# One loop body per quad in place of two, a copied and pre-negated row maximum, and an output stored twice in place of a copy from memory to memory

## The chip, the cores and the metric

The kernel runs on one core of one Trainium2 chip. The metric is the device time of one execution in microseconds (us); the time of a kernel is the median of its runs.

## The reference

The input x is four images of 56 x 56 positions with 256 channels (T = 12544 tokens). Two layers follow each other; the first is a windowed attention, the second is cut here to what the change touches:

```python
# layer 1
t = _to_tokens(x)                                   # [4, 3136, 256]
t = t + attention(_ln_t(t))                         # 8 heads of 32, softmax over all 3136 keys
t = t + mixture(_ln_t(t))                           # 8 experts; each token goes to the expert with
                                                    # the largest gate value, CAP tokens per expert
```

In the mixture a token whose expert is already full adds nothing, so its output is t after the attention, unchanged.

## The kernel before

The kernel is a series of stages, each with its own tiles in on-chip memory and its own program for every engine (`STAGES`): `layer0_project`, `layer0_attend`, `layer0_output`, `layer1_attend`, `layer1_output`, `route`, `experts`. A stage begins when all engines have ended the one before it. What passes from stage to stage lies in scratch tensors in device memory; `t1` holds t after the attention.

**`layer1_attend`** treats a "quad" of four heads of one image at a time: QUADS = 8 of them. A quad has STEPS = 175 steps: 7 column groups of 448 queries (index j) times 25 tiles of 128 keys (index t). In each step TensorE makes four score products (L1387; one per head), ScalarE takes their exponential (L1524), GpSimd adds them in pairs (L1548), and TensorE multiplies by the values (L1340) and, for the softmax's sums, by ones (L1356, L1345). A softmax needs the largest score of each query ahead of time. So a second stream of products (L1314, at most six a step, spread over the quad by the list `PLAN`) goes through three PSUM banks, and VectorE reduces each product to one column of `tops` (L1418, counted by the semaphore `topped`). A group of queries for which all columns are there is a "batch"; there are 7 to a quad, 56 in all. At the end of a batch VectorE reduces `tops` to `top` (`negate`, L1426); one or more steps later TensorE transposes `top` into one of the three banks (`turn_maxima`, L1325); VectorE then writes the negative of the result, split in two parts that the products can hold exactly, to `negh` and `negl` (`split`, L1436 and L1437), reading the bank both times, and only then adds to `topped`. The sync engine (SP) sends both to scratch and back into two extra rows of the queries `qp` (`pass_neg`, L1201 to L1205). The semaphore `chain` counts the steps of `negate` and `split`; CHAIN is how many there are for one batch.

Quad 0 and quad 7 are written out. Quads 1 to 6 are in a loop on every engine whose body holds two quads, so it turns three times and jumps back twice (L1272, L1407, L1484, L1531, L1553).

**`layer1_output`** has 28 tiles of 448 tokens (index k). For each, SP loads the attention's result (L1607) and t (L1609) into ring buffers of four tiles, TensorE projects (L1657), VectorE adds (L1718), normalises (L1736) and leaves t in the tile `ts`, and SP stores `ts` to `t1` (L1614). SP's order is: `load(k + 3)`, then `store_t(k)`. `load(k + 3)` overwrites the buffer of tile k - 1, so SP first waits there until the store of tile k - 1 has landed (L1604; its wait is shown under L1605).

**`route`** finds each token's expert and slot on VectorE (L1844 to L1885), after which GpSimd scatters 112 lists of rows into a table (L1822). Meanwhile SP copies all of `t1` to the output, one transfer per image (L1810), since `experts` overwrites only those rows of the output whose token has a slot. SP waits for the four copies at the end of the stage.

Of the kernel before, what the change touches and what calls it, by code (L numbers as in the profile page):

```python
# [6 lines left out]
F32 = mybir.dt.float32  # L7
# [979 lines left out]
def layer1_attend(nc, A, S):  # L987
# [5 lines left out]
    with ExitStack() as ctx:  # L993
# [22 lines left out]
        vt = sb("vt", [128, KT, 128])  # L1016
        tops = sb("tops", [128, 16, NG])
        top = sb("top", [128, 16])
        negh = sb("negh", [16, 128], F32R)
        negl = sb("negl", [16, 128], F32R)  # L1020
        P = sb("P", [128, 2 * RING, 2, GW])
# [15 lines left out]
        inverted, divided = sem("inverted"), sem("divided")  # L1037
        stored = [sem("stored0"), sem("stored1")]
        steps = sem("steps")
        CHAIN = 3  # L1040
        KGROUPS = [(5 * u, min(5 * u + 5, KT)) for u in range(KT // 5)]
        k_loaded = [sem("k_loaded%d" % w) for w in range(3)]
        v_loaded = [sem("v_loaded%d" % w) for w in range(2)]
# [112 lines left out]
        def _(sp):  # L1156
# [112 lines left out]
                load_q(0, j)  # L1269
            pass_neg(0, 0)  # L1270
            quad(0, True, True)
            with sp.Fori(0, QUADS // 2 - 1) as i:  # L1272
                quad(2 * i + 1, False, True)
                quad(2 * i + 2, False, True)
            quad(QUADS - 1, False, False)
            sp.wait_ge(divided, QUADS * NG)
            sp.sem_inc(steps, 1)
# [6 lines left out]
        def _(pe):  # L1284
# [31 lines left out]
            def turn_maxima(q, batch, i):  # L1316

                count = 4 * (BATCH[batch % NG][1] - BATCH[batch % NG][0])
                if i is None:
                    bank = MAX  # L1320
                else:
                    bank = MAX + i % MAXES
                    pe.wait_ge(topped, FIRST_ENTRIES + q * ENTRIES + i - MAXES + 1)
                pe.wait_ge(chain, (q * NG + batch) * CHAIN + 2)
                pe.transpose(PS[0:count, bank, 0:128], top[:, 0:count], idn[:, :]).then_inc(keyed, 1)  # L1325

            def mix(q, n):
# [76 lines left out]
            pe.wait_ge(cleared, 2)  # L1404
            turn_maxima(0, 0, None)
            quad(0, True, True)
            with pe.Fori(0, QUADS // 2 - 1) as i:  # L1407
                quad(2 * i + 1, False, True)
                quad(2 * i + 2, False, True)
            quad(QUADS - 1, False, False)  # L1410

        @block.vector
        def _(dve):
            def maximum(place, unit, bank):
                batch, hh, t, k = unit
                slot = slot_of(batch, hh, t)
                dve.wait_ge(keyed, place + 1)
                dve.tensor_reduce(tops[0:rows_of(t), slot, k:k + 1], PS[0:rows_of(t), bank, 0:GW],  # L1418
                                  AX_X, ALU.max).then_inc(topped, 1)

            def negate(number, batch, place):

                ch = Count(dve, chain, number * CHAIN + 1)
                count = 4 * (BATCH[batch % NG][1] - BATCH[batch % NG][0])
                dve.wait_ge(topped, place + 1)
                ch.after(dve.tensor_reduce(top[:, 0:count], tops[:, 0:count, :], AX_X, ALU.max))  # L1426

            def split(number, batch, place, bank):

                ch = Count(dve, chain, number * CHAIN + 2)  # L1430
                count = 4 * (BATCH[batch % NG][1] - BATCH[batch % NG][0])
                turned = PS[0:count, bank, 0:128]
                dve.wait_ge(keyed, place + 1)
                dve.sem_inc(steps, 1)
                since(dve, neg_stored, number, 32, 0)
                ch.after(dve.tensor_scalar(negh[0:count, :], turned, -1.0, None, ALU.mult))  # L1436
                ch.after(dve.scalar_tensor_tensor(negl[0:count, :], turned, -1.0, negh[0:count, :].bitcast(F32),  # L1437
                                                  ALU.mult, ALU.subtract))
                dve.sem_inc(topped, 1)

            def invert(q, j, part):

                cols = slice(GW // 4 * part, GW // 4 * (part + 1))
                if part == 0:
                    dve.wait_ge(sums_taken, q * NG + j + 1)
                dve.reciprocal(sums[:, cols], sums[:, cols]).then_inc(inverted, 1)

            def divide(q, j):
                dve.wait_ge(taken, q * NG + j + 1)
                since(dve, stored[j % 2], q, 16 * ((NG + 1 - j % 2) // 2), 16 * (j // 2))  # L1450
                dve.wait_ge(inverted, q * (4 * NG) + 4 * (j + 1))
                dve.tensor_tensor(yo[:, j % 2, :], y[:, j % 2, :], sums[:, :], ALU.mult).then_inc(divided, 1)

            def quad(q, first, more):
                for n in range(STEPS):
                    for entry in kept(n, more):
                        place = FIRST_ENTRIES + q * ENTRIES + place_of(entry, more)
                        batch, bank = entry[1], MAX + place_of(entry, more) % MAXES
                        if entry[0] == "turn":
                            split(q * NG + batch, batch, place, bank)  # L1460
                        else:
                            maximum(place, entry[1:], bank)
                            if entry[1:] == UNITS[LAST_OF[batch]]:
                                negate(q * NG + batch, batch, place)
                    j = n // KT - 1
                    if j >= 0 or not first:
                        if 6 <= n % KT < 10:
                            invert(q if j >= 0 else q - 1, j % NG, n % KT - 6)
                        if n % KT == 10:
                            divide(q if j >= 0 else q - 1, j % NG)  # L1470
                if not more:
                    for part in range(4):
                        invert(q, NG - 1, part)
                    divide(q, NG - 1)

            dve.memset(tops[:, :, :], 0.0).then_inc(chain, 1)
            dve.wait_ge(chain, 1)
            dve.memset(ones[:, :], 1.0).then_inc(cleared, 1)
            for i in range(len(FIRST_UNITS)):
                maximum(i, FIRST_UNITS[i], i % FIRST_BANKS)  # L1480
            negate(0, 0, len(FIRST_UNITS) - 1)
            split(0, 0, FIRST_ENTRIES - 1, MAX)
            quad(0, True, True)
            with dve.Fori(0, QUADS // 2 - 1) as i:  # L1484
                quad(2 * i + 1, False, True)
                quad(2 * i + 2, False, True)
            quad(QUADS - 1, False, False)

        @block.scalar
        def _(act):  # L1490
# [37 lines left out]
                    take_sums(q, NG - 1)  # L1528

            quad(0, True, True)  # L1530
            with act.Fori(0, QUADS // 2 - 1) as i:  # L1531
                quad(2 * i + 1, False, True)
                quad(2 * i + 2, False, True)
            quad(QUADS - 1, False, False)

        @block.gpsimd
        def _(pool):
# [12 lines left out]

            pool.memset(kp[96:98, :, :].bitcast(F32), 1.0).then_inc(cleared, 1)
            quad(0)
            with pool.Fori(0, QUADS // 2 - 1) as i:  # L1553
                quad(2 * i + 1)
                quad(2 * i + 2)
            quad(QUADS - 1)


def layer1_output(nc, A, S):

    with ExitStack() as ctx:
# [37 lines left out]
        def _(sp):  # L1599
            def load(k):  # L1600
                b, g = divmod(k, NG)
                if k >= RL:
                    sp.wait_ge(made, 2 * (k - RL) + 2)
                    sp.wait_ge(t_stored[k % RT], 16 * (k // RT))  # L1604
                    sp.wait_ge(normed, 4 * (k - RT) + 4)  # L1605
                at = slice(GW * g, GW * g + GW)
                sp.dma_start(yT[:, k % RL, :, :], S["y1T"][2 * b:2 * b + 2, :, at].rearrange("c p n -> p c n"))\  # L1607
                  .then_inc(loaded[k % RL], 16)
                sp.dma_start(ts[:, k % RT, :, :], S["t0"][b, at, :].rearrange("(j p) c -> p j c", p=TT))\  # L1609
                  .then_inc(loaded[k % RL], 16)  # L1610

            def store_t(k):
                sp.wait_ge(summed, 2 * k + 2)
                sp.dma_start(S["t1"][GW * k:GW * k + GW, :].rearrange("(j p) c -> p j c", p=TT), ts[:, k % RT, :, :])\  # L1614
                  .then_inc(t_stored[k % RT], 16)

            for dst, src in ((idn[:, :], A["eye"][0:TT, 0:TT]),
                             (wo[:, :, :], A["w_out"].rearrange("(c p) n -> p c n", p=128)),
# [13 lines left out]
            sp.wait_ge(gate_read, G)  # L1632
            sp.dma_start(S["logits"], lg[:, :, :]).then_inc(logits_stored, 16)
            for k in range(RT):
                sp.wait_ge(t_stored[k], 16 * len(range(k, G, RT)))
            sp.wait_ge(zero_stored, 16)
            sp.wait_ge(logits_stored, 16)

# [120 lines left out]
def route(nc, A, S):  # L1759

    with ExitStack() as ctx:
# [28 lines left out]
        PS = ctx.enter_context(nc.psum_tensor("r_ps", [128, 4, 512], F32))  # L1790
        loaded, chain, told, counted, shifted = sem("loaded"), sem("chain"), sem("told"), sem("counted"), sem("shifted")
        exped, table_cleared, scattered = sem("exped"), sem("table_cleared"), sem("scattered")
        emptied, placed, out_copied = sem("emptied"), sem("placed"), sem("out_copied")
        block = ctx.enter_context(nc.Block())

        def over_experts(x):
# [6 lines left out]
        def _(sp):  # L1803
# [2 lines left out]
                sp.dma_start(dst, src).then_inc(loaded, 16)  # L1806
            sp.wait_ge(emptied, 2)
            sp.dma_start(S["table"].rearrange("(p a) b -> p a b", p=112), empty[:, :, :]).then_inc(table_cleared, 16)
            for b in range(B):
                sp.dma_start(A["out"][b].rearrange("(p r) c -> p (r c)", p=112),  # L1810
                             S["t1"][N * b:N * b + N, :].rearrange("(p r) c -> p (r c)", p=112)).then_inc(out_copied, 16)
            sp.wait_ge(table_cleared, 16)
            sp.wait_ge(out_copied, 16 * B)

        @block.gpsimd
        def _(pool):
# [520 lines left out]
```

## Time and profile before

| what | value |
|---|---|
| median of 3 runs | 7386.59 us (7377.3 to 7395.29) |
| the profiled execution, its own time | 7386.59 us |
| its span, first to last instruction | 7384.8 us |
| TensorE / VectorE / ScalarE / GpSimd busy | 93% / 73% / 55% / 50% |
| mean granted TensorE clock, share of full speed | 0.963 |

The span is 1.8 us short of the execution's time, and the profiled execution is the median one. The profile's page has the busy time of each engine and, in 40 slices, the clock that TensorE was granted. A row of the timeline is the start in us, the duration in us, the engine and line, and in brackets how long the engine was idle before it and what released it ("issue" is time in which it waited for nothing that the profile shows). PEld is TensorE's weight load, SPq the sync engine's queue of transfers.

### The profile page before, as it was taken

What the parts mean: (1) busy time and instruction counts of PE and PEld (TensorE: products, weight loads), DVE (VectorE), ACT (ScalarE), POOL (GpSimd) and SP (SyncE); (2) the same over time, 40 slices, a digit from 0 to 9 for tenths busy, and PEclk for the clock granted to TensorE, in tenths of its full rate; (3) what the DMA queues carried; (4) which work ended last, traced back from release to release, by engine and by line L of the source; (5) the groups of instructions that cost most, each with busy time, mean ns of one, the idle gap of its engine ahead of it and who ended that gap; (6) DMA issues with size and microseconds to landing.
All of it is one profiled execution on the core that took longest, in us unless ns stands there. A gap on an engine that the chain in (4) does not pass through costs nothing. (4 is left out here: it accounts for less than half of the span.)

```text
span 7384.8 us, 151886 instructions
## 1 busy us (share of the span) xinstructions
PE 6849.5 (93%) x47456; PEld 4249.4 (58%) x47456; DVE 5365.9 (73%) x12955; ACT 4035.2 (55%) x9389; POOL 3717.6 (50%) x2394
## 2 busy tenths in 40 slices
PE   8699998989999999999999999999999998439999
PEld 5477775655555555554554554554555545338888
DVE  5599995667767767776776776777777765438888
ACT  2499992215665665665665665665665663024444
POOL 5111102215665665665665665666666665455553
PEclk9799999979999999999999999999999999769999
DMA  8534326851021021011012012012011004512221
GB/s 245 131 73 91 70 65 213 255 163 25 13 59 33 13 54 39 12 46 45 15 42 48 15 37 53 12 37 56 12 31 43 5 5 131 158 44 60 64 59 31
DMA packets 385430, 480.29 MB, mean 65 GB/s; under 512 B 64064, under 2 KB 341810, under 8 KB 380663
## 3 DMA queue, kind: packets, MB, share of 16 engines
q1 hardware_dynamic: 361991, 429.57, 22.6%
q0 software_dynamic: 22640, 40.75, 1.9%
q8 instruction: 418, 6.85, 0.4%
q14 instruction: 381, 3.12, 0.1%
HBM read 301.23 MB, written 188.86 MB: 66 GB/s over the span
## 5 line engine op out<-in xcount | busy, mean ns | idle before, releaser
L1418 DVE TENSOR_REDUCE a_tops<-a_ps 128x1 f32<-128x448 f32 x5600 | 3087.3, 613 | 1160.4 <-PE a_ps L1314 1138.5
L1548 POOL TENSOR_TENSOR a_added<-a_P 128x896 f32<-128x896 f32 x1344 | 2800.2, 2103 | 1776.4 <-ACT a_P L1524 1776.4
L1524 ACT ACTIVATE a_P<-a_ps 128x448 f32<-128x448 f32 (+1 forms) x5600 | 2656.5, 547 | 1806.6 <-PE a_ps L1387 1784.2
L1387 PE MATMUL a_ps<-a_qp,a_kp 98*128 98x448 f32 (+1 forms) x5600 | 2187.4, 396 | 34.0 <-ACT a_P L1524 23.1
L1314 PE MATMUL a_ps<-a_kp,a_qp 96*128 96x448 f32 x4704 | 1744.9, 381 | 0.6
L1387 PEld LDWEIGHTS a_ps<-a_qp,a_kp 98*128 98x128 f32 (+1 forms) x5600 | 1038.9, 187 | 1178.8 <-ACT a_P L1524 579.7
L1340 PE MATMUL a_ps<-a_P,a_vt 128*32 128x448 f32 (+1 forms) x11200 | 1327.6, 546 | 0.0
L1314 PEld LDWEIGHTS a_ps<-a_kp,a_qp 96*128 96x128 f32 x4704 | 879.7, 187 | 234.7 <-DVE a_tops L1418 145.7
L1356 PE MATMUL a_ps<-a_added,a_ones 128*32 128x448 f32 x5376 | 645.2, 552 | 0.0
L1340 PEld LDWEIGHTS a_ps<-a_P,a_vt 128*32 128x32 f32 (+1 forms) x11200 | 289.2, 109 | 510.9 <-issue 379.1
L682 ACT ACTIVATE n_P<-n_sm,n_mx 112x280 f32<-112x280 f32 x896 | 468.1, 522 | 96.9 <-DVE n_mx L629 96.7
L582 PE MATMUL n_ps<-n_idn,n_P 112*98 112x112 f32 x2688 | 418.4, 266 | 5.8 <-DVE n_P L639 5.8
L579 PE MATMUL n_ps<-n_idn 112*112 112x112 f32 x1792 | 371.1, 290 | 35.3 <-ACT n_PTs L689 31.8
L689 ACT ACTIVATE n_PTs<-n_ps 98x336 f32<-98x336 f32 x896 | 391.2, 437 | 4.6 <-PE n_ps L582 4.1
L629 DVE CUSTOM_DVE_ANT_0 n_sm<-n_ps,n_bias 112x280 f32<-112x280 f32 x896 | 348.9, 445 | 61.7 <-PE n_ps L571 38.2
L546 POOL CAST n_qp<-n_qn 128x784 fp32r<-128x784 f32 x32 | 52.4, 1637 | 667.3 <-PE n_ps L571 335.6
L2132 ACT ACTIVATE e_h<-e_ps,e_b 128x512 f32<-128x512 f32 (+1 forms) x256 | 171.9, 671 | 338.1 <-PE e_ps L2092 313.3
L639 DVE TENSOR_SCALAR n_P<-n_P,n_rc 112x280 f32<-112x280 f32 x896 | 331.8, 413 | 16.0
L2105 PE MATMUL e_ps<-e_w2h,e_hTh 128*128 128x256 f32 (+1 forms) x1024 | 297.5, 291 | 38.3 <-DVE e_widest L2214 38.3
L579 PEld LDWEIGHTS n_ps<-n_idn 112*112 112x112 f32 x1792 | 253.5, 182 | 114.3 <-ACT n_PTs L689 100.6
L2043 POOL DMA_INDIRECT result<-e_yf,e_tok x128 | 139.9, 1093 | 331.3 <-DVE e_yf L2233 302.6
L582 PEld LDWEIGHTS n_ps<-n_idn,n_P 112*98 112x98 f32 x2688 | 298.5, 132 | 10.6 <-DVE n_P L639 7.9
(196 smaller groups left out, 7860.4 us busy)
## 6 DMA issues: line engine op xcount, KB each, us to landing
a_qp<-scratch_q SPq DMA_DIRECT2D x168, 224.0 KB, 3.8
a_hk<-scratch_k SPq DMA_DIRECT2D x84, 392.0 KB, 6.2
a_kp<-scratch_k SPq DMA_DIRECT2D x96, 320.0 KB, 5.0
scratch_t<-o_ts SPq DMA_DIRECT2D x56, 448.0 KB, 5.5
n_vt<-scratch_vw SPq DMA_DIRECT2D x64, 343.0 KB
e_w<-in_w SPq DMA_DIRECT2D x16, 1024.0 KB, 6.8
scratch_vw<-p_vs SPq DMA_DIRECT2D x56, 224.0 KB
scratch_y0T<-n_yT SPq DMA_DIRECT2D x32, 392.0 KB
```

The costliest lines, as they stand in the source:

```text
L579: pe.matmul(PS[0:TT, turn_bank(m), 384:384 + TT], idn[:, :], idn[:, :], start=True, stop=True)
L582: last = pe.transpose(PS[0:CHUNK, turn_bank(m), TT * c:TT * c + TT], P[:, m % RP, k0:k0 + CHUNK], idn[:, :])
L629: dve.tensor_tensor_reduce(out=sm[:, hh, :], in0=PS[0:TT, hh, 0:KEYS], in1=bias[:, hh, case, :], scale=1.0, scalar=3.0e38, op0=ALU.add, op ...
L682: act.activation(P[:, m % RP, :], sm[:, m % 4, :], ACT.Exp, bias=mx[:, m % 8:m % 8 + 1], scale=-1.0, accum_out=rs[:, m % 8:m % 8 + 1]).the ...
L689: act.activation(PTs[:, m % 8, :], PS[0:CHUNK, turn_bank(m), 0:3 * TT], ACT.Copy).then_inc(copied, 1)
L1314: pe.matmul(PS[0:rows, MAX + i % MAXES, 0:GW], left, right, start=True, stop=True).then_inc(keyed, 1)
L1340: last = pe.matmul(PS[HD * hh:HD * hh + HD, MIX, 0:GW], vt[0:rows, t, HD * hh:HD * hh + HD], P[0:rows, (2 * n + hh // 2) % (2 * RING), hh ...
L1356: last = pe.matmul(PS[HD * hh:HD * hh + HD, SUM, 0:GW], ones[:, :], added2[:, (2 * (PAIRS * j + u) + hh // 2) % 6, hh % 2, :], start=(u == ...
L1387: pe.matmul(PS[0:rows_of(t), i_s % 3, 0:GW], kp[0:98, hh, 128 * t:128 * t + rows_of(t)], qp[0:98, hh, GW * j:GW * j + GW], start=True, sto ...
L1418: dve.tensor_reduce(tops[0:rows_of(t), slot, k:k + 1], PS[0:rows_of(t), bank, 0:GW], AX_X, ALU.max).then_inc(topped, 1)
L1524: act.activation(P[0:rows_of(t), (2 * n + pair) % (2 * RING), hh % 2, :], PS[0:rows_of(t), (4 * n + hh) % 3, 0:GW], ACT.Exp).then_inc(expe ...
L1548: pool.tensor_tensor(added2[:, a % 6, :, :], P[:, (2 * n + pair) % (2 * RING), :, :], P[:, (2 * n + 2 + pair) % (2 * RING), :, :], ALU.add ...
```

## The change

It has three parts.

1. In `layer1_attend` the loops over quads hold one quad per turn: on SP, TensorE, VectorE and ScalarE they run over q = 1 to 6, on GpSimd over q = 1 to 7, where it also takes in the last quad.
2. `negate` gets one more VectorE instruction, which multiplies `top` by -1 before it is transposed. `split` now copies the bank to a new tile `neg`, adds to `topped` at once and waits for that; `negh` is then a copy of `neg`, and `negl` a subtraction, both from on-chip SBUF memory. CHAIN goes from 3 to 4.
3. `layer1_output` stores each tile `ts` twice, to `t1` and to the output, and SP's waits count both. The four copies from `t1` to the output in `route`, and SP's wait for them, are gone.

```diff
-        CHAIN = 3
+        CHAIN = 4
...
-            with sp.Fori(0, QUADS // 2 - 1) as i:
-                quad(2 * i + 1, False, True)
-                quad(2 * i + 2, False, True)
+            with sp.Fori(1, QUADS - 1) as q:
+                quad(q, False, True)
             quad(QUADS - 1, False, False)
...
-                pe.wait_ge(chain, (q * NG + batch) * CHAIN + 2)
+                pe.wait_ge(chain, (q * NG + batch) * CHAIN + 3)
...
                 ch.after(dve.tensor_reduce(top[:, 0:count], tops[:, 0:count, :], AX_X, ALU.max))
+                ch.after(dve.tensor_scalar(top[:, 0:count], top[:, 0:count], -1.0, None, ALU.mult))
...
-                turned = PS[0:count, bank, 0:128]
                 dve.wait_ge(keyed, place + 1)
+                dve.tensor_copy(neg[0:count, :], PS[0:count, bank, 0:128]).then_inc(topped, 1)
+                dve.wait_ge(topped, place + 1)
                 dve.sem_inc(steps, 1)
                 since(dve, neg_stored, number, 32, 0)
-                ch.after(dve.tensor_scalar(negh[0:count, :], turned, -1.0, None, ALU.mult))
-                ch.after(dve.scalar_tensor_tensor(negl[0:count, :], turned, -1.0, negh[0:count, :].bitcast(F32),
-                                                  ALU.mult, ALU.subtract))
-                dve.sem_inc(topped, 1)
+                ch.after(dve.tensor_copy(negh[0:count, :], neg[0:count, :]))
+                ch.after(dve.tensor_tensor(negl[0:count, :], neg[0:count, :], negh[0:count, :].bitcast(F32), ALU.subtract))
...
-            with pool.Fori(0, QUADS // 2 - 1) as i:
-                quad(2 * i + 1)
-                quad(2 * i + 2)
-            quad(QUADS - 1)
+            with pool.Fori(1, QUADS) as q:
+                quad(q)
...
-                    sp.wait_ge(t_stored[k % RT], 16 * (k // RT))
+                    sp.wait_ge(t_stored[k % RT], 32 * (k // RT))
...
-                sp.dma_start(S["t1"][GW * k:GW * k + GW, :].rearrange("(j p) c -> p j c", p=TT), ts[:, k % RT, :, :])\
-                  .then_inc(t_stored[k % RT], 16)
+                for dst in (S["t1"][GW * k:GW * k + GW, :], A["out"][b, GW * g:GW * g + GW, :]):
+                    sp.dma_start(dst.rearrange("(j p) c -> p j c", p=TT), ts[:, k % RT, :, :])\
+                      .then_inc(t_stored[k % RT], 16)
...
-            for b in range(B):
-                sp.dma_start(A["out"][b].rearrange("(p r) c -> p (r c)", p=112),
-                             S["t1"][N * b:N * b + N, :].rearrange("(p r) c -> p (r c)", p=112)).then_inc(out_copied, 16)
             sp.wait_ge(table_cleared, 16)
-            sp.wait_ge(out_copied, 16 * B)
```

## Rows read from the trace of the kernel before

**Rows 1.** The page: span, then busy time of each engine.

```profile
span 7384.8 us, 151886 instructions
PE 6849.5 (93%) x47456; PEld 4249.4 (58%) x47456; DVE 5365.9 (73%) x12955; ACT 4035.2 (55%) x9389; POOL 3717.6 (50%) x2394
```

**Rows 2.** Timeline of SP: the store in step 12 of quads 1 to 5 and 7.

```profile
2252.03 0.40 SPq L1227 DMA_DIRECT2D scratch_y1T<-a_yo  x1
...
2814.39 0.39 SPq L1227 DMA_DIRECT2D scratch_y1T<-a_yo  x1
...
3383.97 0.39 SPq L1227 DMA_DIRECT2D scratch_y1T<-a_yo  x1
...
3946.30 0.39 SPq L1227 DMA_DIRECT2D scratch_y1T<-a_yo  x1
...
4511.57 0.39 SPq L1227 DMA_DIRECT2D scratch_y1T<-a_yo  x1
...
5636.39 0.38 SPq L1227 DMA_DIRECT2D scratch_y1T<-a_yo  x1
```

**Rows 3.** Timeline of TensorE: starts of quads 2, 3 and 5.

```profile
2774.52 0.47 PE L1387 MATMUL a_ps<-a_qp,a_kp 98*128 98x448 f32 x1
...
3339.53 0.47 PE L1387 MATMUL a_ps<-a_qp,a_kp 98*128 98x448 f32 x1 [2.47 <-issue]
...
3341.55 1.72 PE L1340 MATMUL a_ps<-a_P,a_vt 64*32 64x448 f32 x8
...
4471.60 0.46 PE L1387 MATMUL a_ps<-a_qp,a_kp 98*128 98x448 f32 x1 [2.68 <-issue]
...
4473.43 0.96 PE L1340 MATMUL a_ps<-a_P,a_vt 64*32 64x448 f32 x8
```

**Rows 4.** The lines of `negate` and `split`: durations in ns min/median/max.

```profile
L1426 DVE TENSOR_REDUCE a_top<-a_tops x56: 240/269/271, 1643.2 to 6049.8; 128x16 f32<-128x112 f32 x32, 128x12 f32<-128x84 f32 x24
...
L1436 DVE TENSOR_SCALAR a_negh<-a_ps x56: 269/269/279, 1644.1 to 6052.4; 16x128 fp32r<-16x128 f32 x32, 12x128 fp32r<-12x128 f32 x24
...
L1437 DVE SCALAR_TENSOR_TENSOR a_negl<-a_ps,a_negh x56: 278/279/281, 1644.4 to 6052.7; 16x128 fp32r<-16x128 f32 x32, 12x128 fp32r<-12x128 f32 x24
```

**Rows 5.** Timeline of VectorE: reductions right behind a `negate`, a `split`, a `negate`.

```profile
2274.03 2.22 DVE L1418 TENSOR_REDUCE a_tops<-a_ps 128x1 f32<-128x448 f32 x4 [0.95 <-PE a_ps L1314]
...
2277.13 2.22 DVE L1418 TENSOR_REDUCE a_tops<-a_ps 128x1 f32<-128x448 f32 x4 [0.39 <-PE a_ps L1314]
...
2665.54 1.69 DVE L1418 TENSOR_REDUCE a_tops<-a_ps 128x1 f32<-128x448 f32 x3
```

**Rows 6.** `layer1_output`: SP's waits (us in total, times, longest).

```profile
SPq L1605 <- DMA scratch_t<-o_ts: 123.6, 23, 6.5
```

**Rows 7.** `layer1_output`: SP's timeline, fifth load, one turn, last load.

```profile
6182.13 0.39 SPq L1607 DMA_DIRECT2D o_yT<-scratch_y1T  x1
...
6202.09 0.39 SPq L1607 DMA_DIRECT2D o_yT<-scratch_y1T  x1
...
6203.04 0.49 SPq L1614 DMA_DIRECT2D scratch_t<-o_ts  x1
6208.56 0.39 SPq L1607 DMA_DIRECT2D o_yT<-scratch_y1T  x1
...
6341.87 0.39 SPq L1607 DMA_DIRECT2D o_yT<-scratch_y1T  x1
```

**Rows 8.** A window (engines' busy us, PEclk, DMA share, GB/s); transfers, 6170 to 6360.

```profile
6200.00:6220.00 20.00, 19.74 (x136) 17.31 (x135) 18.91 (x57) 3.21 (x9) 8.91 (x12) 1.00 0.70 208
...
q1 hardware_dynamic: 32529, 37.10, 67.9%
```

**Rows 9.** `route`: the copies' issue and landing, and the scatters.

```profile
6370.22 2.58 SPq L1810 DMA_DIRECT2D result<-scratch_t  x4
...
DMA to landing us min/median/max: 12.7/26.5/44.2
...
L1822 POOL DMA_INDIRECT scratch_table<-r_rows,r_slotu x112: 937/943/1077, 6398.0 to 6536.8; - x112
```

More of the change, by code:

```diff
@@ L1018, in layer1_attend @@
         top = sb("top", [128, 16])
+        neg = sb("neg", [16, 128])
         negh = sb("negh", [16, 128], F32R)
@@ L1406, in _ @@
             quad(0, True, True)
-            with pe.Fori(0, QUADS // 2 - 1) as i:
-                quad(2 * i + 1, False, True)
-                quad(2 * i + 2, False, True)
+            with pe.Fori(1, QUADS - 1) as q:
+                quad(q, False, True)
             quad(QUADS - 1, False, False)
@@ L1426, in negate @@
                 ch.after(dve.tensor_reduce(top[:, 0:count], tops[:, 0:count, :], AX_X, ALU.max))
+                ch.after(dve.tensor_scalar(top[:, 0:count], top[:, 0:count], -1.0, None, ALU.mult))
             def split(number, batch, place, bank):
-                ch = Count(dve, chain, number * CHAIN + 2)
+                ch = Count(dve, chain, number * CHAIN + 3)
                 count = 4 * (BATCH[batch % NG][1] - BATCH[batch % NG][0])
-                turned = PS[0:count, bank, 0:128]
                 dve.wait_ge(keyed, place + 1)
+                dve.tensor_copy(neg[0:count, :], PS[0:count, bank, 0:128]).then_inc(topped, 1)
+                dve.wait_ge(topped, place + 1)
                 dve.sem_inc(steps, 1)
                 since(dve, neg_stored, number, 32, 0)
-                ch.after(dve.tensor_scalar(negh[0:count, :], turned, -1.0, None, ALU.mult))
-                ch.after(dve.scalar_tensor_tensor(negl[0:count, :], turned, -1.0, negh[0:count, :].bitcast(F32),
-                                                  ALU.mult, ALU.subtract))
-                dve.sem_inc(topped, 1)
+                ch.after(dve.tensor_copy(negh[0:count, :], neg[0:count, :]))
+                ch.after(dve.tensor_tensor(negl[0:count, :], neg[0:count, :], negh[0:count, :].bitcast(F32), ALU.subtract))
             def invert(q, j, part):
@@ L1483, in _ @@
             quad(0, True, True)
-            with dve.Fori(0, QUADS // 2 - 1) as i:
-                quad(2 * i + 1, False, True)
-                quad(2 * i + 2, False, True)
+            with dve.Fori(1, QUADS - 1) as q:
+                quad(q, False, True)
             quad(QUADS - 1, False, False)
@@ L1530, in _ @@
             quad(0, True, True)
-            with act.Fori(0, QUADS // 2 - 1) as i:
-                quad(2 * i + 1, False, True)
-                quad(2 * i + 2, False, True)
+            with act.Fori(1, QUADS - 1) as q:
+                quad(q, False, True)
             quad(QUADS - 1, False, False)
@@ L1612, in store_t @@
             def store_t(k):
+                b, g = divmod(k, NG)
                 sp.wait_ge(summed, 2 * k + 2)
-                sp.dma_start(S["t1"][GW * k:GW * k + GW, :].rearrange("(j p) c -> p j c", p=TT), ts[:, k % RT, :, :])\
-                  .then_inc(t_stored[k % RT], 16)
+                for dst in (S["t1"][GW * k:GW * k + GW, :], A["out"][b, GW * g:GW * g + GW, :]):
+                    sp.dma_start(dst.rearrange("(j p) c -> p j c", p=TT), ts[:, k % RT, :, :])\
+                      .then_inc(t_stored[k % RT], 16)
             for dst, src in ((idn[:, :], A["eye"][0:TT, 0:TT]),
@@ L1634, in _ @@
             for k in range(RT):
-                sp.wait_ge(t_stored[k], 16 * len(range(k, G, RT)))
+                sp.wait_ge(t_stored[k], 32 * len(range(k, G, RT)))
             sp.wait_ge(zero_stored, 16)
@@ L1792, in route @@
         exped, table_cleared, scattered = sem("exped"), sem("table_cleared"), sem("scattered")
-        emptied, placed, out_copied = sem("emptied"), sem("placed"), sem("out_copied")
+        emptied, placed = sem("emptied"), sem("placed")
         block = ctx.enter_context(nc.Block())
```

## The prediction

> **What bounds the kernel now.** I read the page first, for which engine is nearest to full, then the stretches that the change touches, one view each. The page has TensorE busy for 93% of the span and VectorE for 73% [rows 1]. But this is a chain of stages, so each part of the change is read in its own stage.
>
> In `layer1_attend` I looked for the length of a quad. SP's store in step 12 of each quad is a clean mark. From quad 1 to 2 it takes 2814.39 - 2252.03 = 562.36 us, from 3 to 4 562.33, and from 5 to 7 (5636.39 - 4511.57) the two that remain are made up of one span without and one at the loop's exit, 1124.82 together, 562.41 each [rows 2]. From 2 to 3 it takes 569.58 and from 4 to 5 565.27 [rows 2]. Those two are the ones where the loop of two quads jumps back. So a quad costs 562.4 us, a jump back costs 7.2 and 2.9 us on top, and the exit nothing.
>
> The timeline of TensorE at the same places shows why. At the start of quad 2, with no jump, its first score product has no idle time beside it. At the starts of quads 3 and 5 TensorE waited 2.47 and 2.68 us for nothing but "issue", its own instructions [rows 3]. After the first of them the eight products of L1340 took 1.72 us, after the second 0.96 [rows 3]: in the first case the clock fell to the lower of its two levels (1.2 in place of 2.4 GHz) after the idle time, in the second it didn't. The fall is the difference of the two intervals, 569.58 - 565.27 = 4.3 us [rows 2].
>
> In `layer1_output` the question is which wait ends last for a load. SP waited 123.6 us in 23 waits for the landing of the store to `t1` before it could load again [rows 6]. One undisturbed turn goes: load 6202.09, store 6203.04, next load 6208.56, so 6.47 us, of which 5.5 are the store's way to landing and back [rows 7]. The mean turn is (6341.87 - 6182.13) / 23 = 6.95 us [rows 7]. VectorE is busy for 18.91 of 20 us there and the transfer engines for 70% [rows 8], so VectorE is a close second, at some 6.3 us a tile. In `route` the copies are issued at 6370.22 and the last lands 44.2 us after its issue, at about 6416, while GpSimd's scatters run from 6398.0 to past 6536.8 and end the stage [rows 9].
>
> **Part 1, the loops.** Six turns jump back five times where three turns jumped back twice: three jumps more. What each engine executes inside a quad stays; the only thing added is the jump. TensorE's is on the path, as its idle time shows. The jumps of ScalarE, VectorE and GpSimd happen in the same gap, since those engines wait for TensorE's first products; I cost them at nothing under that cover. If it were gone, the nearest price is the same 2.5 us for each. GpSimd also jumps at the start of quad 7, where TensorE doesn't; it is busy for half of the span [rows 1] and its 2.5 us would delay only the sums, three steps behind. Cost: 3 x 2.8 = 8.4 us (2.9 by the interval, 2.47 and 2.68 by the idle time; bounds 7.4 to 8.7). Then the clock: of two jumps one let it fall. With five jumps at the same odds 2.5 fall instead of 1, so +1.5 x 4.3 = 6.5 us; bounds are one fall fewer (-4.3) and four more (+17.2).
>
> The Trainium skill speaks for and against this price. "Advanced Engine Details and Errata", section Control Flow Timing, has a compare-and-branch at about 108 ns; by it three jumps would cost 0.3 us. "Runtime: NRT & Kernel Launch", section Instruction fetch mechanics, says that a taken branch out of the loaded window forces a fetch of the target page before execution goes on. The trace, with 2.47 and 2.68 us of idle time at the jumps, agrees with the second.
>
> **Part 2, the maxima.** One VectorE instruction more in `negate`, on 128 x 12 or 128 x 16, and one more in `split`. No row has the first; the nearest is the reduction of the same tile, 0.27 us, which reads seven times as much [rows 4]. With its wait it lies between 0.1 and 0.3; I take 0.2. `split` was 0.27 + 0.28 [rows 4]; it becomes a copy of 0.27, and two operations on the same 12 or 16 x 128 from SBUF, together 0.55 at most by the same rows and, as a low end, half of that. So `split` grows by 0 to 0.4 us with its added wait. Behind a `split` VectorE was idle for 0.39 us waiting for the next product, and behind a `negate` in one place 0.95 [rows 5]: there both are hidden. In other places a `negate` stands in the middle of a step, with the next reduction already there: the row at 2665.54 has no idle time [rows 5]. There the 0.2 us pushes the reductions, and TensorE only where it already waits for a bank. If that held for all 56 batches it would be 11 us; I take a fifth of them, 2 us. The earlier release of the bank by 0.3 us can gain at most 56 x 0.3 = 17 us, if TensorE waited for that bank each time; but the product right behind a turn needs the next bank, and VectorE was the one that idled (0.39), so I take nothing. What is late next is `pass_neg`, by half a microsecond; it starts a step after the turn and its result is needed several steps (3.2 us each, 562.4 / 175) later, so this is hidden, except at the stage's start, where everything waits for the first: +0.5 us. Part 2: +2.5 us, bounds -17 and +11.
>
> **Part 3, the second store.** The copy that goes away ended at about 6416 and the stage at over 6537, 120 us later, so it saves nothing: what hid it was the scatters. What is added is one transfer of 448 KB in each of 28 tiles, and the load for tile k + 3 now waits for both stores of tile k - 1. The price of a transfer: in 190 us queue 1 moved 37.10 MB in 67.9% of the engines' time [rows 8], so a transfer of 0.459 MB takes 190 x 0.679 x 0.459 / 37.10 = 1.6 us of all 16 engines. Three of them fill 4.8 us of the 6.47 of a turn; the rest is issue and landing, which don't shrink. SP issues the second store 0.5 us behind the first, well before the engines have moved the first three, so only the engines' 1.6 us is added. The undisturbed turn becomes 6.47 + 1.6 = 8.1 us. If the disturbed turns of before (mean 6.95) are absorbed by the new slack, the stage grows by 23 x (8.07 - 6.95) + 1.6 for the first such wait = 27 us; if not, by 24 x 1.6 = 38. I take 32. Bounds: below, SP's issue alone, 24 x 0.5 = 12 us, if the engines took the second store into their idle time; above, the transfer at the window's mean 208 GB/s, 2.2 us, so 24 x 2.2 = 53.
>
> **The sum** is made against the profiled execution, 7386.59 us, which is also the median: 8.4 + 6.5 + 2.5 + 32 = +49.4, so 7436 us.
>
> **Rivals.**
> - *The second store is mostly absorbed.* The transfer engines are idle for 30% of the stage [rows 8]. For it: 1.6 us fits into the idle time of a turn. Against: that idle time lies between the landing and the next load, which now comes later still. It gives 8.4 + 6.5 + 2.5 + 12 = +29, 7416 us.
> - *TensorE's clock falls more.* All three new jumps let it fall and the one of the second old jump too, 4 x 4.3 = 17.2, and in `layer1_output`, where TensorE is busy for 19.74 of 20 us now [rows 8] and would be for about three quarters, slow stretches make the turns longer: 45 in place of 32. Sum 8.4 + 17.2 + 2.5 + 45 = +73, 7460 us. For it: a gap of 2.47 us was enough once; against: 2.68 was not.
> - *Nothing to be measured.* The jumps cost only themselves and the second store fits into idle time: between 7386 and 7398. Against it stand the two long intervals [rows 2].
> - *Faster.* The copies filled the transfer engines for 44 us [rows 9]; if code or tables of `route` came late because of them, their removal gives back up to 44 us, and 7386.6 + 17.4 - 44 = 7360 us if the second store is also free. It decides only where it gives back more than parts 1 and 3 cost, 47 us by my sum, which is more than all of it. Against it: the scatters began at 6398 [rows 9], inside the copies' time, and depend on VectorE alone.
>
> **How the numbers follow.** My forecast 0.50 (its own range 7422 to 7450), absorbed 0.17, clock 0.17, nothing 0.10, faster 0.06. A measurement of this kernel tells 0.2% (15 us) from no change. Slower is the first three, 0.84. The predicted time is the likeliest case's, 7436. The range reaches from the absorbed case less 6 us of part 1's and part 2's bounds, 7410, to the clock case plus 2, 7462; it leaves out 0.16.
>
> **What would show it.** Marks of step 12 of quads 1 to 6 that are 565 us apart, or 569.6 where the clock fell, each with 2.5 to 2.7 us of "issue" ahead of TensorE's first score product; reductions behind `split` that still wait for TensorE; loads in `layer1_output` 8.1 us apart with SP waiting for both stores, and VectorE idle between tiles; `route` as long as before. I am wrong if the turn stays under 7.3 us, if a one-quad body jumps for less than 1 us, or if `route` shrinks.

## The result and the profile after

The changed kernel takes 7566.0 us (median of 4 runs, 7560.8 to 7569.9) against 7390.9 of the kernel before, a ratio of 1.0244 with a 95% interval of 1.0228 to 1.0259. It is slower by about 180 us; the forecast was 7436 us, at most 7462. The profiled execution took 7583.4 us, 17 us above the median; `experts`, which the change doesn't touch, was 16.6 us longer in it than in the profile before, so that much of the profile's difference isn't the change's.

From the first instruction of each stage to that of the next, the two traces give:

| stage | before, us | after, us | difference |
|---|---|---|---|
| `layer1_attend` | 4596.4 | 4748.6 | +152.2 |
| `layer1_output` | 205.9 | 233.1 | +27.2 |
| `route` | 182.3 | 181.2 | -1.1 |

The page of the changed kernel, beside [rows 1]:

```profile
span 7580.5 us, 152247 instructions
PE 6935.9 (91%) x47456; PEld 4285.7 (57%) x47456; DVE 5484.6 (72%) x13067; ACT 4039.6 (53%) x9389; POOL 3717.9 (49%) x2394
```

VectorE has 112 instructions more, two for each of 56 batches, and is busy 119 us longer. If it is theirs, that is over 1 us for each of these small instructions.

The marks of step 12 of quads 1, 2, 6 and 7, beside [rows 2]:

```profile
2268.64 0.40 SPq L1228 DMA_DIRECT2D scratch_y1T<-a_yo  x1
...
2853.18 0.39 SPq L1228 DMA_DIRECT2D scratch_y1T<-a_yo  x1
...
5197.64 0.39 SPq L1228 DMA_DIRECT2D scratch_y1T<-a_yo  x1
...
5776.39 0.38 SPq L1228 DMA_DIRECT2D scratch_y1T<-a_yo  x1
```

From quad 6 to 7 there is no jump, and still it takes 578.75 us where 562.4 were forecast. So 16.3 us a quad have nothing to do with the loops. With a jump it is 584.5, and 585.8 on average over the five. The lines of `negate` and `split` after the change (ns, min/median/max; L1426 is the new multiplication, L1437 and L1438 make `negh` and `negl`), beside [rows 4]:

```profile
L1426 DVE TENSOR_SCALAR a_top<-a_top x56: 173/175/1649, 1644.0 to 6203.5; 128x16 f32<-128x16 f32 x32, 128x12 f32<-128x12 f32 x24
...
L1437 DVE CAST a_negh<-a_neg x56: 214/217/665, 1645.2 to 6206.1; 16x128 fp32r<-16x128 f32 x32, 12x128 fp32r<-12x128 f32 x24
...
L1438 DVE TENSOR_TENSOR a_negl<-a_neg,a_negh x56: 278/2073/2087, 1645.5 to 6206.4; 16x128 fp32r<-16x128 f32 x32, 12x128 fp32r<-12x128 f32 x24
```

The same subtraction on the same 12 or 16 partitions takes 0.28 us or 2.07, and the long value is the median. The timeline around one batch of quad 1 shows what it stands behind:

```profile
2291.64 4.15 POOL L1545 TENSOR_TENSOR a_added<-a_P 128x896 f32<-128x896 f32 x2 [3.03 <-ACT a_P L1522]
...
2292.74 0.27 DVE L1433 COPY a_neg<-a_ps 12x128 f32<-12x128 f32 x1
...
2293.60 0.22 DVE L1437 CAST a_negh<-a_neg 12x128 fp32r<-12x128 f32 x1 [0.59 <-DVE a_neg L1433]
...
2293.85 2.08 DVE L1438 TENSOR_TENSOR a_negl<-a_neg,a_negh 12x128 fp32r<-12x128 f32 x1
...
2296.05 2.22 DVE L1417 TENSOR_REDUCE a_tops<-a_ps 128x1 f32<-128x448 f32 x4
...
2296.73 0.47 PE L1314 MATMUL a_ps<-a_kp,a_qp 96*128 96x448 f32 x1 [2.03 <-DVE a_tops L1417]
...
2297.91 1.50 PE L1340 MATMUL a_ps<-a_P,a_vt 128*32 128x448 f32 x8
```

GpSimd's first add ends at 2293.7, and only then is the cast done. GpSimd's second add starts at once; the subtraction, begun at 2293.85, ends at 2295.93, just behind that add's end at 2295.79. In the trace each of the 31 long subtractions begins 0.15 to 0.19 us after the start of a GpSimd add and ends 0.14 to 0.15 us after its end; the other 25 begin when no add is running, and take 0.28 us. The reduction of `tops` ahead of the multiplication (L1425) begins inside an add in 32 of 56 batches and never takes more than 0.27 us. The three banks for the maxima are then all full, TensorE waits 2.03 us (it has 31 idle times of 1.9 to 2.1 us that end with a reduction of VectorE; before the change it had none), and right after that its clock is at the lower of its two levels: the eight products of L1340 take 1.50 us, where 0.96 is usual.

In `layer1_output`, beside [rows 6] and [rows 7], SP's waits and the fifth and last load:

```profile
SPq L1600 <- DMA result<-o_ts: 136.9, 23, 7.2
```

```profile
6336.45 0.39 SPq L1602 DMA_DIRECT2D o_yT<-scratch_y1T  x1
...
6522.33 0.39 SPq L1602 DMA_DIRECT2D o_yT<-scratch_y1T  x1
```

The mean turn is (6522.33 - 6336.45) / 23 = 8.08 us, from 6.95, and SP waits for the second store.

### The profile page after: what moved, and what is told of

Read it like the earlier page. It is cut to its first block and busy times, and to the rows that moved or that the text cites. A ratio compares the mean times of both kernels' runs of the same rounds, so it can differ in the third digit from the quotient of the medians.

```text
span 7580.5 us, 152247 instructions
## 1 busy us (share of the span) xinstructions
PE 6935.9 (91%) x47456; PEld 4285.7 (57%) x47456; DVE 5484.6 (72%) x13067; ACT 4039.6 (53%) x9389; POOL 3717.9 (49%) x2394
## 5 line engine op out<-in xcount | busy, mean ns | idle before, releaser
L1340 PE MATMUL a_ps<-a_P,a_vt 128*32 128x448 f32 (+1 forms) x11200 | 1343.0, 551 | 0.0
L1340 PEld LDWEIGHTS a_ps<-a_P,a_vt 128*32 128x32 f32 (+1 forms) x11200 | 291.4, 109 | 521.1 <-issue 395.5
L1314 PE MATMUL a_ps<-a_hk,a_hq 96*128 96x448 f32 x784 | 295.6, 378 | 14.2 <-DVE a_tops L1417 13.7
```

The lines of the kernel that those rows point to most:

```text
L1314: pe.matmul(PS[0:rows, MAX + i % MAXES, 0:GW], left, right, start=True, stop=True).then_inc(keyed, 1)
L1340: last = pe.matmul(PS[HD * hh:HD * hh + HD, MIX, 0:GW], vt[0:rows, t, HD * hh:HD * hh + HD], P[0:rows, (2 * n + hh // 2) % (2 * RING), hh ...
```

## The experiments

### Part 2 alone and its two halves

`maxima_only` is the kernel before with part 2, as in the diff of the change.

> The kernel before with part 2 alone (the negated row maximum, the copy to neg, both parts made from SBUF). Theory: VectorE instructions that read two SBUF operands, or run SBUF to SBUF, stand still while a GpSimd add is running; the subtraction takes 2.07 us in place of 0.28 in 31 of 56 batches and TensorE waits for a bank behind it, then loses clock. The changed kernel's quad without a jump was 578.75 us against 562.4, so 8 x 16.3 = 131 us: 7391 + 131 = 7522 us. Rival, that the loops and part 2 only cost together: under 7450 us.

It took 7508.4 us, ratio 1.0165 (1.0148 to 1.0182), +122 us. The rival falls: part 2 costs by itself two thirds of the whole loss. It is a little less than the 131 us expected.

`negate_only` has the extra multiplication, but the split reads the bank:

```diff
+                ch.after(dve.tensor_scalar(top[:, 0:count], top[:, 0:count], -1.0, None, ALU.mult))
...
-                ch.after(dve.tensor_scalar(negh[0:count, :], turned, -1.0, None, ALU.mult))
-                ch.after(dve.scalar_tensor_tensor(negl[0:count, :], turned, -1.0, negh[0:count, :].bitcast(F32),
-                                                  ALU.mult, ALU.subtract))
+                ch.after(dve.tensor_copy(negh[0:count, :], turned))
+                ch.after(dve.tensor_tensor(negl[0:count, :], turned, negh[0:count, :].bitcast(F32), ALU.subtract))
```

> The kernel before with the extra instruction of negate (top times -1, SBUF to SBUF), but both parts of the split made from the PSUM bank as before. Theory: the extra instruction took 0.96 to 1.65 us in place of 0.17 in 24 of 56 batches, 28 us in all; its cost to the time is that or less, since part of it falls where VectorE idles: 7391 + 15 to 30 = 7406 to 7421 us. Rival, that each stall also costs TensorE its clock as behind the subtraction: 7450 us or more.

It took 7427.9 us, ratio 1.0052 (1.0036 to 1.0069), +38 us with an interval of 27 to 51: the middle is above my range for the theory and below the rival's. `layer1_attend` itself grew by 27.5 us in its profile, inside the range. A part of the rival's mechanism is there: TensorE waits 1.2 us eight times for the reduction behind a stalled multiplication, and five of these waits are followed by the lower clock, 17.1 us in all. Its lines of the multiplication and the subtraction:

```profile
L1427 DVE TENSOR_SCALAR a_top<-a_top x56: 172/174/1650, 1641.9 to 6076.4; 128x16 f32<-128x16 f32 x32, 128x12 f32<-128x12 f32 x24
...
L1438 DVE TENSOR_TENSOR a_negl<-a_ps,a_negh x56: 278/279/281, 1643.1 to 6079.0; 16x128 fp32r<-16x128 f32 x32, 12x128 fp32r<-12x128 f32 x24
```

This is the sharpest pair of rows in the study. The subtraction is the same operation, on the same shapes, with the same rounding and beside the same GpSimd adds, but one operand comes from the PSUM bank (`a_ps`) in place of SBUF (`a_neg`). It never takes more than 0.281 us, where it took 2.07, and 31 of the 56 begin while an add is running, as in the changed kernel.

`split_only` has the other half, the copy to SBUF and the early release, with no instruction more in `negate`:

```diff
-                turned = PS[0:count, bank, 0:128]
                 dve.wait_ge(keyed, place + 1)
+                dve.tensor_scalar(neg[0:count, :], PS[0:count, bank, 0:128], -1.0, None, ALU.mult).then_inc(topped, 1)
+                dve.wait_ge(topped, place + 1)
...
+                ch.after(dve.tensor_copy(negh[0:count, :], neg[0:count, :]))
+                ch.after(dve.tensor_tensor(negl[0:count, :], neg[0:count, :], negh[0:count, :].bitcast(F32), ALU.subtract))
```

> The kernel before with the new split alone: the bank is copied negated to neg, released early, and negh and negl are made from SBUF; no extra instruction in negate. Theory: this holds most of part 2, the subtraction with two SBUF operands; 31 stalls of 1.8 us plus the clock lost behind each: 7391 + 100 to 115 = 7491 to 7506 us. Rival, that the early release repays it: under 7440 us.

It took 7483.3 us, ratio 1.0121 (1.0104 to 1.0138), +89 us, somewhat less than the 100 to 115 expected, with `layer1_attend` 99.8 us longer in its profile. The early release repays nothing that can be seen. The two halves make 38 + 89 = 127 us, part 2 as a whole 122: they add up.

### GpSimd's adds cut in four

`maxima_adds_in_four` is `maxima_only` with each GpSimd add made in four instructions:

```diff
-                            pool.tensor_tensor(added2[:, a % 6, :, :], P[:, (2 * n + pair) % (2 * RING), :, :],
-                                               P[:, (2 * n + 2 + pair) % (2 * RING), :, :], ALU.add).then_inc(added, 1)
+                            for part in range(4):
+                                cols = slice(GW // 4 * part, GW // 4 * (part + 1))
+                                last = pool.tensor_tensor(added2[:, a % 6, :, cols], P[:, (2 * n + pair) % (2 * RING), :, cols],
+                                                          P[:, (2 * n + 2 + pair) % (2 * RING), :, cols], ALU.add)
+                            last.then_inc(added, 1)
```

> As maxima_only, but each GpSimd add of 128 x 896 is made in four pieces of 128 x 224, each an instruction of some 0.55 us; the result is the same. Theory of the lock held for one GpSimd instruction: the subtraction now takes at most 0.28 + 0.6 us and most of part 2's cost is gone: 7391 + 10 to 50 us. Rival, that the subtraction is slow by itself (12 or 16 partitions, rounding to float32r, two SBUF operands): it keeps its 2.07 us and the time stays at 7522 us. Second rival: more GpSimd instructions make the adds late, and the softmax's sums become the limit: above 7540 us.

It took 7420.0 us, ratio 1.0045 (1.0028 to 1.0062), +33 us: 89 of part 2's 122 us are gone, though VectorE does exactly the same. The subtraction in this kernel:

```profile
L1440 DVE TENSOR_TENSOR a_negl<-a_neg,a_negh x56: 278/654/665, 1648.7 to 6091.7; 16x128 fp32r<-16x128 f32 x32, 12x128 fp32r<-12x128 f32 x24
```

The median duration fell with the length of one GpSimd instruction: the subtraction from 2.07 to 0.65 us, the add from 2.10 to 0.66. Both rivals fall: the subtraction isn't slow by itself, and the adds don't become late. No run has the cut adds without part 2, so what the cut itself costs or gains isn't known.

### Part 1 alone, and no loop at all

`loops_only` has the diff's loops and nothing else. `unrolled` replaces them:

```diff
-            with pe.Fori(0, QUADS // 2 - 1) as i:
-                quad(2 * i + 1, False, True)
-                quad(2 * i + 2, False, True)
+            for q in range(1, QUADS - 1):
+                quad(q, False, True)
```

and likewise on the other four engines.

> The kernel before with part 1 alone, one quad per turn of the loops. Forecast of record: three jumps more at 2.8 us and 1.5 falls of TensorE's clock more at 4.3 us, +15 us, 7404 us; bounds +4 to +26. Rival, that a jump costs only its own 0.1 us: no change. Second rival: the quads of a one-quad body are longer in the middle too, above +30 us.

It took 7412.4 us, ratio 1.0020 (1.0011 to 1.0030), +15 us (8 to 22), as forecast. The marks of quads 3, 4 and 5 in its profile:

```profile
3393.93 0.39 SPq L1227 DMA_DIRECT2D scratch_y1T<-a_yo  x1
...
3958.87 0.39 SPq L1227 DMA_DIRECT2D scratch_y1T<-a_yo  x1
...
4528.75 0.39 SPq L1227 DMA_DIRECT2D scratch_y1T<-a_yo  x1
```

One interval is 564.9 us, the next 569.9: a jump without and one with a fall of the clock, the same two values as in the kernel before. Four of the five jumps in this profile are of the longer kind. `output_only`, `no_copy`, `ring6` and `output_ring6`, whose `layer1_attend` is that of the kernel before, have a low stretch at both jumps, and 568.3 to 571.8 us for each of their eight intervals with a jump. So with the kernel before, whose own profile had one fall in two jumps, nine of ten jumps let the clock fall, and not one in two.

> The kernel before with quads 1 to 6 written out, no loop and no jump in layer1_attend. If each jump costs 2.5 us and now and then TensorE's clock, the time falls by 5 to 10 us with no interval over 563 us between the marks of two quads: 7393 - 8 = 7385 us, which a measurement may just not tell from before. Rival, that longer straight code comes late from memory: slower.

It took 7382.3 us, ratio 0.9993 (0.9983 to 1.0003): the sign is as expected, but a measurement doesn't tell it from no change. `layer1_attend` was 4590.2 us long, 6.2 less than before. That no interval would be over 563 us was wrong: between the marks of quads 1 to 7 there are 562.9 to 563.7 us, 0.9 more than the 562.4 inside the loop's body, so the straight code gives part of the gain back. Why it is slower wasn't tried.

### Part 3 alone, the copies alone, and longer rings

`output_only` has part 3 of the diff.

> The kernel before with part 3 alone, each tile stored to t1 and to the output, no copies in route. Forecast of record: the turn goes from 6.95 to about 8.1 us and the stage grows by 27 to 38 us, route stays; 7389 + 32 = 7421 us. In the changed kernel the stage grew by 27.2 us. Rival, that the transfer fits into idle time: +12 us or less. Rival, that the copies' removal gives something back: route shorter than 181 us.

It took 7420.8 us, ratio 1.0034 (1.0021 to 1.0047), +25 us. The stage grew to 231.1 us and `route` stayed at 182.4.

`no_copy` takes the copies out and adds nothing, so it leaves out the output's rows whose token has no slot:

```diff
-            for b in range(B):
-                sp.dma_start(A["out"][b].rearrange("(p r) c -> p (r c)", p=112),
-                             S["t1"][N * b:N * b + N, :].rearrange("(p r) c -> p (r c)", p=112)).then_inc(out_copied, 16)
...
-            sp.wait_ge(out_copied, 16 * B)
```

> The kernel before without the four copies of t1 to the output and without SP's wait for them; it leaves out the rows of the output whose token has no slot. Theory: the copies lie under the scatters, so no change, 7389 us within 0.2%, and route stays at 182 us. Rival: they hold up route and give back up to 44 us, 7345 us.

It took 7393.3 us, ratio 1.0002 (0.9993 to 1.0011), and `route` was 183.6 us long. What the change removed was free.

`ring6` and `output_ring6` lengthen the rings, in the kernel before and in part 3 alone:

```diff
-        RL, RT = 4, 4
+        RL, RT = 6, 6
```

> The kernel before with rings of six tiles in place of four in layer1_output, so that the load of tile k + 3 waits for the store of tile k - 3 and not of k - 1. If SP's wait for the store sets the turn (6.95 us), it falls to VectorE's work, some 6.3 to 6.5 us, and the stage is 10 to 15 us shorter: 7389 - 12 = 7377 us. Rival, that VectorE or TensorE is already the limit: no change, turn 6.9 us.

> Part 3 alone with rings of six tiles, so that loads no longer wait for the two stores just issued. If SP's wait for the landing made the turn 8 us long, the stage of 231 us falls back to between the 205 us of before and the 4 x 1.6 = 6.4 us a turn that four transfers need, so at most 210 us, and the time to 7393 to 7398 us. Rival, that the transfers themselves take the time beside each other: stage stays at 225 us or more, time at 7415 us.

`ring6` took 7393.5 us, ratio 0.9996 (0.9988 to 1.0005): no change. SP no longer waits for a store there, but the mean turn is still 6.55 us and the stage 204.8. The rival holds: VectorE was just as much the limit. `output_ring6`, with a third more bytes to move, took 7374.1 us, ratio 0.9969 (0.9956 to 0.9982), faster than the kernel before; its stage is 186.0 us long and its mean turn 5.75. So part 3 costs nothing once SP doesn't wait for the stores it has just issued. How much of that the transfers would cost by themselves can't be told, for the stage is also 18.8 us shorter than in `ring6`, which was expected by neither theory. The same window of `ring6` and of `output_ring6` (busy us of PE, PEld, DVE, ACT, POOL; PEclk; transfer engines' share; GB/s):

```profile
6200.00:6320.00 120.00, 115.63 (x743) 98.05 (x743) 113.59 (x330) 19.27 (x54) 53.21 (x73) 0.96 0.77 213
```

```profile
6200.00:6320.00 120.00, 119.79 (x830) 106.26 (x830) 109.21 (x380) 22.48 (x63) 58.63 (x84) 1.00 1.06 321
```

VectorE did 380 instructions in less busy time than 330 in `ring6`, and TensorE is now busy for all but 0.2 of the 120 us. The line that differs is the normalisation, which reads and writes SBUF, in `ring6` and then in `output_ring6`:

```profile
L1736 DVE TENSOR_SCALAR o_xn<-o_ts,o_mv,o_rstd x112: 400/809/980, 6185.4 to 6360.3; 112x256 f32<-112x256 f32 x112
```

```profile
L1738 DVE TENSOR_SCALAR o_xn<-o_ts,o_mv,o_rstd x112: 405/409/820, 6195.5 to 6351.0; 112x256 f32<-112x256 f32 x112
```

It is the same stall behind GpSimd, whose additions to `o_ts` take 0.77 us in the median of `ring6` and 0.73 in that of `output_ring6`. In `ring6` 67 of the 112 normalisations take over 1.3 times the shortest, and all 67 begin while such an addition is running; in `output_ring6` there are five. Four instructions a tile, 25 us less in all over 28 tiles, are 0.9 us a tile, about the 0.8 us of the turn; no run isolates this share. Why the two engines run past each other in one kernel and not in the other wasn't tried; that it is a matter of when loads land is my reading only.

### Both gains together

`best` is `output_ring6` with the quads written out as in `unrolled`.

> Output_ring6 and unrolled together: each tile stored twice with rings of six, quads 1 to 6 written out, the maxima as in the kernel before. If the two gains (0.9969 and 0.9993) add up: 0.996, some 7360 us, faster than both kernels. Rival, that the gain of output_ring6 hung on a lucky phase of GpSimd and VectorE in layer1_output that a shift of the stage before destroys: stage back above 200 us, and no more than 0.9985.

It took 7365.3 us, ratio 0.9965 (0.9952 to 0.9977), against 1.0244 of the changed kernel, and its `layer1_output` is 184.5 us long. The gain survives a shift of the stage in time. That `unrolled` adds to it can't be told from these intervals.

## Why the prediction was wrong

**The step that failed** is part 2, "I take 0.2" for the multiplication and "together 0.55 at most by the same rows" for the two operations from SBUF, "there both are hidden", sum +2.5 us with an upper bound of +11. Measured: +122 us. The rows behind it, [rows 4], were of instructions that read a PSUM bank or reduce; I carried their durations over to instructions that read and write SBUF only, in a stage where GpSimd runs adds of 2.1 us. VectorE's instructions of that kind stood still until the running GpSimd instruction had ended: the subtraction for 2.07 us in place of 0.28 whenever an add was running, 31 times of 31. The Trainium skill has this rule, in "SBUF — State Buffer", section Who interferes with whom: copies, casts and tensor_scalar in their two-port modes contend with GpSimd for a port pair that they share, and the second to issue blocks for the whole instruction of the first; a tensor_tensor with both inputs in SBUF contends with a GpSimd instruction that reads SBUF; an instruction with at most one SBUF input, outside the two-port modes, doesn't contend, and a tensor_reduce never does on this chip. The trace agrees: tensor_scalar up to 1.65 us, cast up to 0.67, tensor_tensor 2.07 (0.28 with one operand from PSUM), tensor_reduce 0.27 at most.

The trace of the kernel before had the sign, in a line that I read for its place and not for its spread. It is the same normalisation:

```profile
L1736 DVE TENSOR_SCALAR o_xn<-o_ts,o_mv,o_rstd x112: 400/414/914, 6179.0 to 6356.9; 112x256 f32<-112x256 f32 x112
```

Equal shapes, no wait in between, and a maximum of more than twice the minimum: 50 of the 112 took over 1.3 times the shortest, and 46 of these began while GpSimd was adding to `o_ts`. That row would have set the upper bound of each added instruction at the length of a GpSimd instruction of its stage, 2.1 us, so 56 x 3 x 2.1 = 350 us, and no longer 11.

**What the stalls cost** comes in two parts. For each kernel I added up from its trace the time by which L1426, L1437 and L1438 exceed their shortest, the time at the lower clock in `layer1_attend` (after its opening; 10.2 us in the kernel before), of which at most half is lost, as the lower level is half of the upper, and 2.6 us for each added jump:

| kernel | stalls | lower clock | sum: stalls + half of the added lower clock + jumps | measured growth of the stage |
|---|---|---|---|---|
| changed | 92.1 | 129.7 | 92.1 + 59.7 + 7.8 = 159.6 | 152.2 |
| `maxima_only` | 93.1 | 81.9 | 93.1 + 35.8 = 128.9 | 126.0 |
| `split_only` | 67.4 | 71.7 | 67.4 + 30.7 = 98.1 | 99.8 |
| `negate_only` | 27.3 | 17.1 | 27.3 + 3.4 = 30.7 | 27.5 |
| `maxima_adds_in_four` | 30.2 | 23.9 | 30.2 + 6.8 = 37.0 | 34.4 |
| `loops_only` | 0 | 44.4 | 17.1 + 7.8 = 24.9 | 21.5 |

All six come out within 8 us, and one profile is no surer than that: the same `layer1_attend` took 4596.4 us in the kernel before and 4599.1 to 4603.3 in the four others that have it. So the stalls are on the path almost in full, and the idle time that they make for TensorE costs by this estimate a third to a half as much again in clock where the subtraction stalls (`maxima_only`, `split_only`). That the stalls weren't hidden is a second miss of the same step: "VectorE was idle for 0.39 us" [rows 5] was true, but it is a cover of 0.39 us, and I hadn't asked what a longer instruction would hold up. It holds up the third bank, and TensorE behind it.

**Part 1** came out as forecast: +15 us against 14.9. The price of a jump held: 2.4 to 3.1 us of "issue" at each jump of `loops_only`. The odds didn't: I went from one fall to 2.5, and the profiles have two falls in most kernels with the old loops and four in `loops_only`. So both counts were too low, by one and by one and a half, and that the sum still came out is partly luck. In the changed kernel all five jumps let the clock fall; 585.8 with against 578.75 without is 7 us each, like a jump with a fall, and the intervals there also hold part 2's falls, so this can't be split further.

**Part 3** was forecast at +32 and came out at +25 (16 to 35); the turn at 8.1, and is 8.08. The copies' removal gave nothing, as forecast. Two things in its working were off all the same. I called SP's wait the limit of the old turn and VectorE "a close second", but with the wait gone (`ring6`) nothing was gained: the two were about level. And a transfer costs less of the engines' time than 1.6 us: `output_ring6` moves four in 5.75 us, 1.44 each at most.

**The rivals.** "Faster" fell with `no_copy`. "TensorE's clock falls more" was right on the jumps, as all five of the changed kernel let it fall (51 us at the lower clock), but most of the time at the lower clock was elsewhere: 17 more stretches, 79 us, behind part 2's stalls, which it didn't have. Its 45 us for `layer1_output` didn't come either; the stage grew by 27. None of my cases let part 2 cost more than 11 us, and so the range ended 100 us short. The three parts alone make 122 + 15 + 25 = 162 us, the whole change about 180 (168 to 191); with the intervals of the parts, this leaves little that is owed to their being together.

## What to carry to other kernels

An operation's duration from one place of a trace holds in another only if its operands lie in the same memories and the same neighbours are running. Before VectorE work is moved from a PSUM bank to SBUF copies, look at what GpSimd runs at that time: each small instruction can take as long as one GpSimd instruction, and shorter GpSimd instructions, or one operand left in PSUM, take that away. A line whose maximum is twice its minimum at one shape is worth a look before anything is predicted from its mean.

## What the runs showed of the hardware

- One VectorE subtraction on 12 x 128 or 16 x 128 numbers took 0.28 us or 2.07, by the memory of one operand and by whether a GpSimd add was running.
- A short idle time of TensorE was often, not always, followed by a stretch at its lower clock: in the changed kernel 22 of 36 idle times of 1.9 to 3.1 us were, 130 us at the lower clock in all, against one stretch of 10.2 us before. The length didn't decide: in `negate_only` five of eight idle times of 1.2 us were, and the two of 2.4 and 2.5 us weren't.
- A second store of each tile cost 1.1 us a turn where SP waited for it, and nothing that could be measured where it didn't (0.9969 of the kernel before), though the transfer engines then moved 321 GB/s in place of 213.
